# Normalised adjacency product on one core: loads of the first tiles cut and reordered, partial sums spread by GpSimd, the last unit cut differently

### Which function is being tuned?

```python
def ref(x, adj, weight):              # x 4096x256, adj 4096x4096, weight 256x256, all float32
    deg  = jnp.sum(adj, axis=1)
    dinv = (deg + 1.0) ** (-0.5)
    aug  = dinv[:, None] * (adj + jnp.eye(4096)) * dinv[None, :]
    h    = jax.nn.relu(aug @ x @ weight)
    v    = x + h
    return (v - mean(v)) / sqrt(var(v) + 1e-5)      # over the 256 columns
```

### Which lines change?

The second natural halves of tiles 2 and 3 come in two transfers each, as tile 1's did, and tile 1's second half is issued ahead of unit 1's first half. The 16 small copies that spread the partial column sums go from VectorE to GpSimd, which does each behind a wait for the one before. In the last unit only its last 128-row tile of matrix columns is still cut into two row parts: its first three tiles are multiplied at full width into one bank. The tables of orders are new throughout.

```diff
-NATS += [(1, 1, 0, 0, 2048), (1, 1, 1, 0, 1024), (1, 1, 1, 1024, 2048)]
-for tile in range(2, 24):
+for tile in range(1, 4):
+    NATS += [(tile, 1, 0, 0, 2048), (tile, 1, 1, 0, 1024), (tile, 1, 1, 1024, 2048)]
+for tile in range(4, 24):
     NATS += [(tile, 1, 0, COLUMN_SUMS[0][3] * P if tile // TB in COLUMN_SUMS[0][0] else 0, 2048), (tile, 1, 1, 0, 2048)]
-HALVED = range(FIRST - 1, FIRST + 7)
+HALVED = range(FIRST - 1, FIRST + 9)
-LOAD_AFTER = [0, 2, 2, 5, 6, 6, 7, 8, 9, 10, 11, 13, 13, 13, 13, 16, 16, 17, 17, 18, 18, 19, 19, 20, 21, 22, 24, 26,
+LOAD_AFTER = [0, 1, 1, 3, 5, 5, 5, 6, 6, 7, 9, 10, 11, 12, 12, 13, 14, 15, 16, 18, 18, 18, 18, 19, 20, 20, 21, 25, 25,
...
-XS_AFTER = [7, 9, 15, 17, 20, 20, 29, 31, 34, 34, 43, 49, 49, 49, 49]
+XS_AFTER = [6, 11, 14, 17, 19, 23, 28, 32, 37, 37, 38, 48, 49, 49, 49]
...
-DEGREE_AT = [0, 16, 52, 57, 75, 90, 105, 113, 129, 155, 176, 213, 230, 256, 283, 315, 337, 365, 389]
+DEGREE_AT = [3, 17, 45, 55, 77, 88, 115, 120, 130, 154, 176, 200, 226, 246, 287, 315, 339, 387, 392]
...
-PARTIAL_AT = [88, 354]
+PARTIAL_AT = [83, 368]
+SPREADS = (P // Q) ** 2
+SPREAD_BEHIND = [units[-1] for units in SUMMED_UNITS]
...
+            def spread_sums(i):
+                blocks = COLUMN_SUMS[i][0]
+                a, b = blocks[0] * TB, (blocks[-1] + 1) * TB
+                parts = colpart[:, :].rearrange("p (t j) -> p t j", j=P // Q)
+                pool.wait_ge(partial, i + 1)
+                for j in range(P // Q):
+                    for g in range(P // Q):
+                        nc.gpsimd.tensor_copy(natsum[j * Q:(j + 1) * Q, a:b, SUM_COLS - 2 - g],
+                                              parts[g * Q:(g + 1) * Q, :, j]).then_inc(spread, 1)
+                        pool.wait_ge(spread, i * SPREADS + j * (P // Q) + g + 1)
+
             for n in range(UNITS):
                 if n in DIAG:
                     add_identity(n)
...
+                if n in SPREAD_BEHIND:
+                    spread_sums(SPREAD_BEHIND.index(n))
...
             add_last(0, 0)
-            add_last(0, 1)
             aggregate(last - 1)
             variance(last - 1)
+            add_last(0, 1)
+            take_shift(last - 1)
             add_last(1, 0)
-            take_shift(last - 1)
             residual(last, *LAST_TILES[0])
-            statistics(last, *HALVES[0])
             add_last(1, 1)
-            statistics(last, HALVES[0][1], LAST_TILES[0][1])
+            statistics(last, *LAST_TILES[0])
             aggregate(last, *LAST_TILES[0])
             residual(last, *LAST_TILES[1])
...
+            def multiply_last():
+                i = TB - 1
+                pe.wait_ge(added, ROWBLOCKS + 2)
                 for c in range(CT):
+                    for k in range(i):
+                        pe.wait_ge(lo_ready, split_done(LAST, k))
+                        last_products(z[1][c], c, k, 0, TB, k == 0, k == i - 1)
+                    pe.wait_ge(lo_ready, split_done(LAST, i))
+                    a, b = LAST_TILES[0]
+                    last_products(z[1][c], c, i, a, b, False, True).then_inc(closed, 1)
+                a, b = LAST_TILES[1]
+                pe.wait_ge(z_ready, 2 * NB)
+                last_products(z[ROWBLOCKS - 1][0], 0, i, a, b, True, True).then_inc(closed, 1)
+                turn_last(0, 0)
+                turn_last(0, 1)
+                last_products(z[ROWBLOCKS - 1][1], 1, i, a, b, True, True).then_inc(closed, 1)
+                turn_last(1, 0)
+                turn_last(1, 1)
```

More of the change, by code:

```diff
@@ L143 @@
 TRANSFERS = [(0, 0), (0, 1), (1, 0), (1, 1)] + [(n, None) for n in range(2, UNITS)]
-LOAD_AFTER = [0, 2, 2, 5, 6, 6, 7, 8, 9, 10, 11, 13, 13, 13, 13, 16, 16, 17, 17, 18, 18, 19, 19, 20, 21, 22, 24, 26,
-              26, 26, 27, 28, 28, 28, 31, 32, 33, 33, 33, 35, 36, 36, 38, 39, 40, 41, 41, 43, 44, 44, 45, 46, 47, 48,
-              48]
-XS_AFTER = [7, 9, 15, 17, 20, 20, 29, 31, 34, 34, 43, 49, 49, 49, 49]
+LOAD_AFTER = [0, 1, 1, 3, 5, 5, 5, 6, 6, 7, 9, 10, 11, 12, 12, 13, 14, 15, 16, 18, 18, 18, 18, 19, 20, 20, 21, 25, 25,
+              26, 26, 26, 27, 27, 28, 29, 30, 33, 34, 34, 35, 35, 37, 38, 38, 39, 40, 40, 41, 43, 44, 44, 45, 47, 47,
+              48, 48]
+XS_AFTER = [6, 11, 14, 17, 19, 23, 28, 32, 37, 37, 38, 48, 49, 49, 49]
 GROUPS = [(0, 1), (1, 2), (2, 3), (3, 4), (4, 5), (5, 6), (6, 7), (7, 8), (8, 9), (9, 11), (11, 13), (13, 14),
@@ L155 @@
 BY_ACT = [m for m in range(len(NATS)) if m not in BY_VECTOR]
[L156 to L160, removed]
@@ L161 @@
-COPY_AT = [32, 41, 41, 44, 73, 77, 77, 77]
+SUM_AT = [0, 0, 3, 9, 16, 18, 42, 47, 47, 50, 54, 55, 67, 78, 88, 92, 106, 107, 114, 122, 131, 132, 147, 148, 153,
+          155, 159, 170, 170, 179, 196, 200, 208, 213, 214, 220, 226, 235, 243, 250, 274, 275, 285, 287, 307, 309,
+          309, 314, 319, 330, 331, 339, 351, 359, 359, 365, 383, 386, 392, 392]
+ROOT_AT = [3, 18, 48, 57, 82, 94, 118, 123, 135, 165, 180, 212, 228, 259, 295, 317, 344, 391, 395]
+HIGH_AT = [5, 23, 53, 62, 90, 98, 120, 123, 136, 168, 187, 216, 238, 263, 313, 320, 344, 399, 399]
@@ L166 @@
+COPY_AT = [33, 33, 45, 45, 72, 72, 72, 77]
 BY_DVE = sorted([*BY_VECTOR, *HALVED])
 COLUMN_UNITS = [n for units in SUMMED_UNITS for n in units[1:]]
-SUM_V_AT = [0, 0, 15, 16, 16, 49, 49, 56, 56]
-DEGREE_AT = [0, 16, 52, 57, 75, 90, 105, 113, 129, 155, 176, 213, 230, 256, 283, 315, 337, 365, 389]
[L170 to L173, removed]
@@ L174 @@
-COLUMNS_AT = [45, 64, 71, 152, 160, 170, 175, 186, 190, 278, 283, 284, 292, 301, 316, 322, 326, 334, 341, 350]
-PARTIAL_AT = [88, 354]
+SUM_V_AT = [0, 0, 8, 16, 16, 29, 41, 43, 44, 53, 53]
+DEGREE_AT = [3, 17, 45, 55, 77, 88, 115, 120, 130, 154, 176, 200, 226, 246, 287, 315, 339, 387, 392]
+FACTOR_AT = [3, 19, 51, 56, 81, 88, 115, 123, 130, 163, 177, 208, 231, 248, 304, 319, 340, 387, 394]
+LOW_AT = [6, 20, 52, 61, 86, 94, 119, 126, 132, 164, 183, 212, 239, 257, 311, 321, 342, 399, 399]
+SPILL_AT = [32, 32, 33, 36, 64, 65, 73, 76, 103, 107, 107, 107, 144, 147, 147, 147, 197, 199, 203, 203, 271, 271, 273,
+            273, 353, 353, 357, 362]
@@ L178 @@
+COLUMNS_AT = [51, 63, 71, 149, 156, 170, 176, 189, 195, 276, 289, 294, 309, 309, 309, 317, 328, 338, 349, 351]
+PARTIAL_AT = [83, 368]
+SPREADS = (P // Q) ** 2
+SPREAD_BEHIND = [units[-1] for units in SUMMED_UNITS]
 W_STEP = SUB * PARTS.index((W0 - 2, 0))
@@ L255, in build @@
         consts = sem("consts")
+        partial = sem("partial")
+        spread = sem("spread")
         diag_ready = sem("diag_ready")
@@ L691, in degrees @@
                     dve.wait_ge(nat_summed_v, by_vector(m))
+                for k, (blocks, _, _, _) in enumerate(COLUMN_SUMS):
+                    if a // TB in blocks:
+                        dve.wait_ge(spread, (k + 1) * SPREADS)
                 nc.vector.tensor_reduce(deg[:, 0:b - a], natsum[:, a:b, :], AX.X, ALU.add).then_inc(var_ready, 1)
@@ L706, in take_degrees @@
             def take_degrees(i):
-                blocks = COLUMN_SUMS[i][0]
-                a, b = blocks[0] * TB, (blocks[-1] + 1) * TB
                 dve.wait_ge(summed, SUMMED[SUMMED_UNITS[i][-1]])
                 link(nc.vector.transpose(colturn[:, :], colsum[:, :]))
[L713 to L720, removed]
+                if i:
+                    dve.wait_ge(spread, i * SPREADS)
+                nc.vector.tensor_reduce(colpart[:, :], colturn[:, :].rearrange("p (b r) -> p b r", r=Q), AX.X,
+                                        ALU.add).then_inc(partial, 1)
             def spill(i, s):
@@ L750, in add_last @@
             def add_last(h, c):
-                a, b = LAST_TILES[h]
-                s = (1, ROWBLOCKS - 1)[h]
-                dve.wait_ge(z_ready, 2 * NB)
+                a, b = (0, TB) if h == 0 else LAST_TILES[1]
+                zr = z[(1, ROWBLOCKS - 1)[h]][c]
+                dve.wait_ge(z_ready, 2 * NB + h * (c + 1))
                 dve.wait_ge(closed, ROW_CLOSED + NB + 2 * h + c + 1)
                 to = zacc[:, NB - 1, c, a * P:b * P]
-                nc.vector.tensor_tensor(to, to, z[s][c][:, a * P:b * P], ALU.add).then_inc(z_ready, 1)
+                nc.vector.tensor_tensor(to, to, zr[:, a * P:b * P], ALU.add).then_inc(z_ready, 1)
             def lo_of_w():
@@ L939, in multiply @@
                     turn(e)
[L941 to L950, removed]
-                for c in range(CT):
[L953 to L969, removed]
@@ new lines, in last_products @@
+            def last_products(zr, c, i, a, b, start, stop):
+                q, jt = LAST % SPLIT_SLOTS * UNIT + i * RB, subtiles(LAST)[i][1]
+                y_hi = y(jt, 0, c * P, (c + 1) * P)
+                y_lo = y(jt, 1, c * P, (c + 1) * P)
+                h, l = hi[:, q + a * P:q + b * P], lo[:, q + a * P:q + b * P]
+                part = i == TB - 1 and not start
+                zr = zr[:, a * P:b * P]
+                nc.tensor.matmul(zr, y_hi, h, start=start, stop=part, skip_group_check=part)
```

(6 more changed lines are left out.)

### What did one profiled run look like?

One profiled execution on the slowest core, in us unless ns is written; L12 is line 12 of the kernel. 1 busy time (PEld: TensorE's weight loads), 2 busy tenths in 40 slices (PEclk: granted clock), 3 DMA queues, 4 the chain that ended last, 5 costly groups with the idle time before them and its releaser, 6 DMA issues.

```text
span 400.3 us, 5211 instructions
## 1 busy us (share of the span) xinstructions
PE 386.6 (97%) x1814; PEld 322.8 (81%) x1814; DVE 307.1 (77%) x552; ACT 284.1 (71%) x404; POOL 28.2 (7%) x38
## 2 busy tenths in 40 slices
PE   8798999999999999999999999999999999999992
PEld 8576787888888888788888887888888888888892
DVE  2697999967879965567878889859369778878865
ACT  4686786977987698787599868696554477457512
POOL 0011001010000200100112100000000002020000
PEclk9999999999999999999999999999999999999997
DMA  8999999999999999999999999999973444557112
GB/s 303 420 422 419 416 419 422 421 415 422 421 413 422 416 420 419 418 422 415 424 415 423 414 410 415 412 398 385 393 265 111 157 160 135 181 175 258 41 52 105
DMA packets 30088, 135.85 MB, mean 339 GB/s; under 512 B 2544, under 2 KB 2544, under 8 KB 19440
## 3 DMA queue, kind: packets, MB, share of 16 engines
q1 hardware_dynamic: 30064, 135.54, 84.9%
HBM read 131.33 MB, written 4.19 MB: 339 GB/s over the span
## 4 chain that ended last, share of the span: by engine, by line
PE 62%; DMA 14%; DVE 13%; ACT 5%; issue 3%; SPq 1%; POOL 1%; ACTq 0%; DVEq 0%
PE z L929 18%; PE z L933 18%; PE z L930 18%; DMA raw<-in_at 7%; DVE lo L642 6%; DMA xs<-in_x 3%; DMA zacc<-in_nat 3%; ACT natx L524 2%; ACT hi L505 2%; PE z L983 2%; PE z L982 2%; PE z L981 2%; DVE natsum L718 1%; DVE colsum L660 1%; PE z L994 1%
## 5 line engine op out<-in xcount | busy, mean ns | idle before, releaser
L642 DVE TENSOR_TENSOR lo<-raw,hi 128x1024 fp32r<-128x1024 f32 (+1 forms) x132 | 157.2, 1202 | 42.5 <-ACT hi L505 42.3
L505 ACT ACTIVATE hi<-raw 128x1024 fp32r<-128x1024 f32 (+1 forms) x132 | 133.0, 1024 | 37.9 <-PE z L933 22.0
L929 PE MATMUL z<-hi,y_soon 128*128 128x512 f32 x256 | 100.4, 392 | 4.9 <-DVE lo L642 3.3
L933 PE MATMUL z<-hi,y_soon 128*128 128x512 f32 x256 | 100.1, 391 | 0.0
L930 PE MATMUL z<-lo,y_soon 128*128 128x512 f32 x256 | 99.7, 389 | 0.0
L929 PE MATMUL z<-hi,y_late 128*128 128x512 f32 x248 | 96.6, 390 | 0.2 <-DVE zacc L737 0.2
L930 PE MATMUL z<-lo,y_late 128*128 128x512 f32 x248 | 96.6, 389 | 0.0
L933 PE MATMUL z<-hi,y_late 128*128 128x512 f32 x248 | 96.5, 389 | 0.0
L524 ACT ACTIVATE natx<-natx 128x2048 f32<-128x2048 f32 (+4 forms) x44 | 62.8, 1429 | 6.1 <-DMA natx<-in_nat 5.8
L929 PEld LDWEIGHTS z<-hi,y_soon 128*128 128x128 f32 x256 | 48.1, 188 | 17.3 <-DVE lo L642 6.0
L933 PEld LDWEIGHTS z<-hi,y_soon 128*128 128x128 f32 x256 | 48.0, 188 | 11.3 <-DVE y_soon L702 1.3
(11 more groups left out here) (66 smaller groups left out, 294.6 us busy)
## 6 DMA issues: line engine op xcount, KB each, us to landing
raw<-in_at SPq DMA_DIRECT2D x62, 1024.0 KB, 11.8
natx<-in_nat SPq DMA_DIRECT2D x25, 1024.0 KB, 13.5
early<-in_nat SPq DMA_DIRECT2D x16, 1024.0 KB, 14.5
natx<-in_nat SPq DMA_DIRECT2D x8, 768.0 KB, 13.2
xs<-in_x SPq DMA_DIRECT2D x16, 256.0 KB, 13.0
natx<-in_x SPq DMA_DIRECT2D x8, 512.0 KB, 9.1
out<-natx SPq DMA_DIRECT2D x7, 512.0 KB, 5.4
early<-in_nat SPq DMA_DIRECT2D x4, 768.0 KB, 14.3
```

The source lines that it names most:

```text
L505: nc.scalar.activation(split_at(hi, n, h * size, size), raw_at(n, h * size, size), ACT.Copy).then_inc(hi_ready, 1)
L642: nc.vector.tensor_tensor(split_at(lo, n, h * size, size), raw_at(n, h * size, size), split_at(hi_f, n, h * size, size), ALU.subtract).the ...
L929: nc.tensor.matmul(z[s][c][:, :], y_hi, hi[:, a:a + RB], start=opens, stop=False)
L933: done = nc.tensor.matmul(z[s][c][:, :], y_lo, hi[:, a:a + RB], start=False, stop=closes)
```

### How long did it take before?

| | |
|---|---|
| time, median of 3 | 402.64 us |
| the profiled execution: its own time / its span | 402.76 us / 400.3 us |
| mean granted TensorE clock | 0.993 |
| busy: PE, DVE, ACT, POOL | 386.6, 307.1, 284.1, 28.2 us |
| PE busy in 15-20, 20-25, 35-40 us | 4.07, 4.16, 3.55 of 5 us |
| PE busy in 40-50, 60-70 us | 9.46, 9.90 of 10 us |
| PE busy in 100-150 and 150-200 us | 50.00 and 50.00 of 50 us |
| DMA moved, most slices from 10 to 260 us | 412 to 425 GB/s |
| DMA moved, slices from 290 us on | 41 to 265 GB/s, most under 185 |

### What did the forecast say?

TensorE was taken to bound the kernel, with gains only in the first 50 us and last 18 us. 402.64 - 2.0 (start) - 0.3 (end) = 400.3, with some given back 400.7 us, range 399.3 to 402.9.

### What happened to the run time?

About level: a run takes 0.44% less time than it did.

| | before | after |
|---|---|---|
| time, median of 18 runs | 402.74 us (402.21 to 403.70) | 400.91 us (399.58 to 402.57) |
| ratio, 95% interval | | 0.9956 [0.9946, 0.9966], 1.8 us less |
| the profiled execution: own time / span | 402.76 / 400.3 us | 399.58 / 397.7 us |
| busy: PE, DVE, ACT, POOL | 386.6, 307.1, 284.1, 28.2 us | 385.4, 300.5, 285.0, 35.8 us |

In the rows, PE is TensorE, DVE VectorE, ACT ScalarE and POOL GpSimd. The profiled execution of after is its quickest of 18, so the two traces stand 3.2 us apart where the medians stand 1.8 us apart. The starts of TensorE's units (first product, us, from the timeline of PE) show where. A unit without a wait takes 5.44 us.

The account below looks back on a forecast made before the run.

Parts of the forecast that it names:

- the start: First 50 us, where TensorE waits for loads: the new order of bytes gains 2.0 us together, the two gains overlapping in part.
- the copies: Copies leaving VectorE, near its limit around 62 us: no gain, since PE waited hardly there.
- the end: Tail, last 18 us: fewer narrow products behind the first turns, 1.0 us less, of which 0.3 us was counted.
- 0.4 us given back: Whole kernel: some of the gain lost to new orders that fit less well, taking 400.3 us to 400.7 us.
- 512 KB fewer ahead of tile 1's last natural piece: Loads at the start: 512 KB fewer issued ahead of this piece, 1.2 us gained at about 420 GB/s.
- by the new order 1 MB fewer stands ahead of it: Tile 2's x, landing at 38.22 us: 1 MB fewer ahead, 2.5 us, so PE's idle time in 35-40 us nearly goes.
- PE waited hardly there: nothing: Around 62 us, where copies leave VectorE: no gain, as TensorE had hardly any wait there.
- The count of products: Last unit: products take 5.5 us either way; behind the first turns 12 narrow ones become 3, 1.0 us less.
- what VectorE's work ahead of the last residual was said to take back: Tail: three residuals, an addition, three statistics and three aggregates ahead of the last residual leave 0.3 of 1.0 us.
- The feared way to a slower kernel: GpSimd's 16 serial copies before unit 10's identity cost 13.8 us, a 4 us stall, 404.3 us; chance of slower 0.12.

### Why was the prediction right in sum and wrong in its terms?

The forecast was 400.7 us, and 400.91 us came. Its terms were 2.0 us from the start, nothing from the copies, and 0.3 us from the end, with 0.4 us given back. Measured part by part, they are 0.0 us (known to about 0.6 us), 0.5 to 0.7 us (two measurements, whose intervals reach from 0 to 1.0 and to 1.4 us) and 1.1 us (0.7 to 1.6 us). The main cause of the gain is the new cut of the last unit: put into the kernel before by itself it took 1.1 us off (ratio 0.9972 [0.9960, 0.9983]). The copies on GpSimd are the rest: both parts together took off 1.8 us (0.9955 [0.9942, 0.9967]), as much as the whole change (0.9956 [0.9946, 0.9966]).

**The start: 2.0 us forecast, nothing measured.** The prediction counted 512 KB fewer ahead of tile 1's last natural piece and 1 MB fewer ahead of tile 2's x as gains. Both counts are right, and both places came earlier: unit 1 started at 19.85 us instead of 20.84, and the wait for tile 2's x, 1.6 us at unit 4, went. The step that failed is "by the new order 1 MB fewer stands ahead of it", taken as a gain for the whole, without what was put behind those bytes. What TensorE needs before unit 5 is the same 14.5 MB (counting 1 MB as 1,024 KB) in either order, and the DMA moves some 420 GB/s from 10 us on. The new order made some transfers earlier by making another later: unit 2's was now issued behind a natural half of 1 MB and landed at about 24.8 us, and unit 2 waited 2.5 us. The waits of units 1 to 6 sum to 5.4 us in both traces. In a kernel that leaves 1 MB out of the new order (half of a piece each of tiles 2 and 3, so that its sums are shorter too), those waits fell to 3.6 us and the time by 2.7 us; unit 2's transfer landed 1.25 us earlier there, as 512 KB fewer ahead of it give at 420 GB/s. On the rate, the Trainium skill, "DMA: Bandwidth & Descriptors", section Specifications, states a ceiling of 435 GB/s on the SBUF side; the slices of the profile before, 412 to 425 GB/s, lie just below it.

The 0.6 us that the start seems to give between the two traces does not hold in others. Unit 6 starts at 50.83 us before and 50.21 after, but in five further executions at 51.84, 51.96 and 51.45 us with the old loads, and at 51.77 and 51.73 us with the new ones (one of them with tile 2's half moved). The first two of the old loads and the two of the new ones ran on one chip and lie within 0.23 us of each other. A single pair of traces can mislead by a whole microsecond here.

**The copies: nothing forecast, 0.5 to 0.7 us measured.** The step that failed is "PE waited hardly there: nothing". It looked only at the idle time of TensorE (PE) near 62 us (0.1 us in 60-70 us). VectorE was held there for 3.15 us and again for 2.86 us at 242 us, and the small waits came later, where its late work was needed: units 9, 10 and 43 started 0.26, 0.30 and 0.49 us late. The busy time hides most of this: a product is listed with 0.39 us while the next starts 0.23 us behind it, so before shows 9.90 of 10 us busy in 60-70 us and 10.00 of 10 in 70-80 us. With the copies on GpSimd those three starts have no wait. In time it is 0.5 us with the copies moved alone (ratio 0.9987 [0.9975, 1.0000]) and 0.7 us as the difference of two runs' ratios (0.9972 without and 0.9955 with them, beside the new end). Neither figure is clear of noise by itself; the trace with the new end and the copies still on VectorE has 0.7 us of waits at these three units, and that with both has none. In the new tables the copies matter more still: put back on VectorE there, with the old end too, the kernel took 405.37 us, 2.0 us more than before, with unit 8 starting 1.60 us late. So the new tables cost time without the move, and the move, beside the new end, does as well with the old tables as with the new.

**The end: 0.3 us forecast, 1.1 us measured.** The count of products was right: 5.5 us ahead of the first turn in either cut, and 1.0 us fewer behind. The mis-sized term is what VectorE's work ahead of the last residual was said to take back, 0.7 of the 1.0 us. In the trace of before, VectorE's timeline shows that it sat idle for products in just this stretch (the brackets give idle time and releaser):

```profile
390.07 1.22 DVE L786 SCALAR_TENSOR_TENSOR natx<-z,natx 128x256 f32<-128x256 f32 x3 [0.61 <-PE z L994]
391.33 0.75 DVE L793 BATCH_NORM_STATS2 stats<-natx 128x6 f32<-128x256 f32 x2
392.69 0.29 DVE L756 TENSOR_TENSOR zacc<-zacc,z 128x128 f32<-128x128 f32 x1 [0.61 <-PE z L968]
...
393.86 0.42 DVE L786 SCALAR_TENSOR_TENSOR natx<-z,natx 128x256 f32<-128x256 f32 x1 [0.21 <-PE z L994]
```

The last two waits, 0.82 us, could be won, and after they are gone: its addition at 389.64 and its last residual at 391.31 us wait for no product.

```profile
389.64 0.29 DVE L777 TENSOR_TENSOR zacc<-zacc,z 128x128 f32<-128x128 f32 x1
...
391.31 0.42 DVE L807 SCALAR_TENSOR_TENSOR natx<-z,natx 128x256 f32<-128x256 f32 x1
```

Besides, operations of a kind overlap at their ends. Three statistics, 0.41 us each by their mean, took 1.07 us in a row, and three aggregates of 0.16 us took 0.32 us. From the first residual of the last block to its last, VectorE needed 2.81 us after (388.50 to 391.31) and 3.79 us before (390.07 to 393.86).

**The feared way to a slower kernel did not come.** It had the 16 copies at 13.8 us, by the price of GpSimd's 128x128 additions. They took 5.88 us the first time, the identity of unit 10 followed at 64.50 us, and unit 10 started without a wait. The second time, at 255.83 us, they took 7.75 us; VectorE waited 2.71 us for them, and no unit of TensorE did.

That the sum came out is luck: an overrated start of 2.0 us stands against 1.3 to 1.5 us missed elsewhere, with 0.4 us set aside for orders that fit less well.

### What carries over to other kernels?

Where the DMA is full and an engine waits for data, add up all bytes that must land before a given piece of work; here a new order only moved the waits, and fewer bytes shortened their sum. To cost a change on a side engine, look for the small waits that come a few units later and not only for those beside it, and read them from the starts of the units rather than from busy time. In a tail, take VectorE's work from start to start in the timeline, and count its idle time there as what can be won.

### What was not expected of the hardware?

GpSimd's copies of 32 partitions by 8 elements took 0.19 us each at the median, but up to 1.12 us. They were long while VectorE worked on operations with two inputs in SBUF (`lo` from `raw` and `hi`, above all). Two stretches of the trace of after show it (busy us and count for PE, PEld, DVE, ACT, POOL, then clock, DMA share, GB/s):

```profile
58.50:61.30 2.80, 2.80 (x14) 2.31 (x13) 2.70 (x3) 1.77 (x4) 2.59 (x4) 1.00 1.01 418
61.30:63.50 2.20, 2.20 (x11) 1.83 (x10) 0.02 (x1) 1.99 (x2) 1.65 (x10) 1.00 1.03 428
```

With VectorE busy, 4 copies filled 2.59 us; with VectorE idle, 10 took 1.65 us. The Trainium skill, "SBUF — State Buffer", section Who interferes with whom, states that a VectorE instruction with two SBUF inputs contends with a GpSimd instruction that reads SBUF, and that the ports they share are an exclusive lock. The trace agrees in kind: in the second pass single copies took 1.07 to 1.12 us beside `lo` operations of 1.21 us. VectorE's `lo` operations kept their 1.21 to 1.23 us there, so the cost fell on GpSimd.

The DMA's start varies between executions: from 5 to 10 us it moved 394 and 393 GB/s in the traces of before and after, and 317, 343, 329 and 329 GB/s in those of four variants (the new end alone, the copies on GpSimd alone, the new transfers and tables alone, and after with one load moved). Units 5 and 6 start about 1 us later in those four than in before. The four ran on one chip; two variants on another chip moved 378 and 389 GB/s. Whether the chip or the execution makes it vary was not tried.
